# Statistics, slot lists and counts rearranged on VectorE, low token parts made on GpSimd, in a fused attention and mixture-of-experts kernel

## What was changed

In the code of VectorE the statistics of block s + 2 stand near the end of round s, ahead of `keys(s + 1, 0)`, where those of block s + 1 stood at the start of round s; the second half of the one-hot table and the addition to the index list stand later in the round. The running count `base` is one row instead of five: the sums over the tiles of a block are done by more matmuls in `ranks`. The low parts of the transposed tokens are computed by GpSimd from a copy in SBUF, which ScalarE writes beside the high part; block 0 keeps the old way. TensorE's `slot_tokens(s - 1)` stands behind the q projections and the second mean square.

```diff
+            def tokens_low(s):                       # gpsimd
+                for c in range(KC):
+                    pool.wait_ge(xhi_ok, KC * s + c + 1)
+                    pool.wait_ge(xall_ok, KC * (s - 1) + c + 1)
+                    g.tensor_tensor(xT_lo[:, c, :], xT_all[:, c, :], xT_hi[:, c, :].bitcast(F32),
+                                    ALU.subtract).then_inc(xlo_ok, 1)
...
+            tokens_low(1)
             with pool.Fori(0, NBLK - 2) as s:
                 outputs_low(s, 0)
                 outputs_low(s, 1)
                 add_residual(s, 0)
                 add_residual(s, 1)
+                tokens_low(s + 2)
...
-            def front(s, banks=xt_banks):
+            def front(s, banks=xt_banks, whole=True):  # scalar
                 for c in range(KC):
                     act.wait_ge(xt_ps, KC * s + c + 1)
                     a.activation(xT_hi[:, c, :], banks[c][:, :], ACT.Copy).then_inc(xhi_ok, 1)
+                    if whole:
+                        a.activation(xT_all[:, c, :], banks[c][:, :], ACT.Copy).then_inc(xall_ok, 1)
...
             def norm_refine(s, chain):               # vector
-                chain.link(v.tensor_tensor(newton[:, :], newton[:, :], var_eps[:, :], ALU.mult))
-                chain.link(v.tensor_scalar(newton[:, :], newton[:, :], -0.5, 1.5, ALU.mult, ALU.add))
-                chain.link(v.tensor_tensor(rstd_x[:, :], rstd_x[:, :], newton[:, :], ALU.mult))
+                chain.link(v.scalar_tensor_tensor(newton[:, :], newton[:, :], -0.5, var_eps[:, :], ALU.mult, ALU.mult))
+                chain.link(v.scalar_tensor_tensor(rstd_x[:, :], newton[:, :], 1.5, rstd_x[:, :], ALU.add, ALU.mult))
...
-                    chain.link(v.tensor_scalar(keep[:, :, :], cum[:, :, :], TOP_P, None, ALU.is_le))
-                    v.tensor_copy(sel[:, :, :], keep[:, :, :]).then_inc(sel_ok, 1)
+                    v.tensor_scalar(sel[:, :, :], cum[:, :, :], TOP_P, None, ALU.is_le).then_inc(sel_ok, 1)
...
             def slots(s, step, chain, bank=rank_bank, s_after=None):
                 if step == 0:
                     dve.wait_ge(rank_ps, s + 1)
-                    for t in range(TT):
-                        chain.link(v.tensor_tensor(base[:, t + 1, :], base[:, t, :],
-                                                   bank[:, TT * NE + t * NE:TT * NE + (t + 1) * NE], ALU.add))
                     v.tensor_tensor(slot[:, :, :], bank[:, 0:TT * NE].rearrange("p (t e) -> p t e", t=TT),
-                                    base[:, 0:TT, :], ALU.add).then_inc(rank_ok, 1)
+                                    base[:, :].unsqueeze(1).to_broadcast([P, TT, NE]), ALU.add)
+                    chain.link(v.scalar_tensor_tensor(keep[:, :, :], cum[:, :, :], TOP_P,
+                                                      from_end[:, :].unsqueeze(2).to_broadcast([P, TT, NE]),
+                                                      ALU.is_gt, ALU.mult))
+                    v.tensor_tensor(base[:, :], base[:, :], bank[:, TT * NE:(TT + 1) * NE], ALU.add).then_inc(rank_ok, 1)
                     return
-                chain.link(v.tensor_scalar(keep[:, :, :], keep[:, :, :], -1.0, 1.0, ALU.mult, ALU.add))
-                chain.link(v.tensor_tensor(keep[:, :, :], keep[:, :, :],
-                                           from_end[:, :].unsqueeze(2).to_broadcast([P, TT, NE]), ALU.mult))
...
             def round_of(...):                       # vector
-                if not last:
+                if first:
                     norm_stats(s + 1, chain)
...
-                if not first:
-                    one_hot(s - 1, 1)
                 masked_scores(s, 6)
                 state(s, 1)
                 masked_scores(s, 7)
-                for c in range(KC):
-                    tokens_low(s + 1, c)
+                if not first:
+                    one_hot(s - 1, 1)
+                slots(s, 0, chain)
+                slots(s, 1, chain, s_after=None if first else s)
+                head_norm(s, 0, chain)
+                queries(s + 1, 0)
                 if not first:
                     add_indices(s - 1)
-                slots(s, 0, chain)
-                slots(s, 1, chain)
-                head_norm(s, 0, chain)
-                queries(s + 1, 0)
+                if more:
+                    norm_stats(s + 2, chain)
                 keys(s + 1, 0)
                 head_norm(s, 1, chain)
...
             def ranks(s, bank=rank_bank):            # tensor
-                mm(bank[:, 0:TT * NE], before[:, :], chosen, start=True, stop=True)
-                mm(bank[:, TT * NE:2 * TT * NE], ones_bf[:, :], chosen, start=True, stop=True).then_inc(rank_ps, 1)
+                mm(bank[:, 0:TT * NE], before[:, :], chosen, start=True, stop=True, skip_group_check=True)
+                for t in range(1, TT):
+                    mm(bank[:, t * NE:TT * NE], ones_bf[:, :], chosen[:, 0:(TT - t) * NE], start=False, stop=True,
+                       skip_group_check=True)
+                for t in range(TT):
+                    last = mm(bank[:, TT * NE:(TT + 1) * NE], ones_bf[:, :], chosen[:, t * NE:(t + 1) * NE], start=False,
+                              stop=True, skip_group_check=True)
+                last.then_inc(rank_ps, 1)
...
             def round_of(s, first, last):            # tensor
-                if not first and not last:
-                    slot_tokens(s - 1)
                 if not last:
                     ranks(s)
                 mean_squares(s, 0)
...
                 pe.wait_ge(xlo_ok, KC * s + 2 * KC)
+                pe.wait_ge(xall_ok, KC * s + KC)
                 project(q_banks[0][1], 1, 0).then_inc(proj_ps, 1)
                 project(q_banks[0][0], 0, 0).then_inc(proj_ps, 1)
                 mean_squares(s, 1)
+                if not first:
+                    slot_tokens(s - 1)
                 pe.wait_ge(rank_ok, s + 1)
```

More of the change, by code:

```diff
@@ L134, in build @@
         w_lo = [sb("w_lo0", [P, WE], F32R)]
-        base = sb("base", [P, TT + 1, NE])
+        base = sb("base", [P, NE])
         from_end = sb("from_end", [P, TT])
@@ L197, in build @@
         oh_rhs = sb1("oh_rhs", [P, TT * NE, 2, NT // P], BF16)
+        xT_all = sb1("xT_all", [P, KC, BLK])
         ph1.close()
@@ L244, in build @@
         names = ("small_in vo_in natural masks counts feat_ok fused_ps fused_ok split_ok setup_dve setup_act "
-                 "x_in xn_ok xt_ps xhi_ok xlo_ok lg_ok proj_ps t2_ok qk_ok qz_ok xstat_ok v_ps v_ok kt_ps kt_ok kv_ps kv_ok "
+                 "x_in xn_ok xt_ps xhi_ok xall_ok xlo_ok lg_ok proj_ps t2_ok qk_ok qz_ok xstat_ok v_ps v_ok kt_ps kt_ok kv_ps kv_ok "
                  "s_ps s_ok pv_ps sq_ok ms_ps ro_ok var_ok rs0_ok ln_x_ok ln_o_ok on_ok onhi_ok onlo_ok wo_ps xr_in yout_free y_ok yr_ok "
@@ L252, in build @@
         (small_in, vo_in, natural, masks, counts, feat_ok, fused_ps, fused_ok, split_ok, setup_dve, setup_act,
-         x_in, xn_ok, xt_ps, xhi_ok, xlo_ok, lg_ok, proj_ps, t2_ok, qk_ok, qz_ok, xstat_ok, v_ps, v_ok, kt_ps, kt_ok, kv_ps, kv_ok,
+         x_in, xn_ok, xt_ps, xhi_ok, xall_ok, xlo_ok, lg_ok, proj_ps, t2_ok, qk_ok, qz_ok, xstat_ok, v_ps, v_ok, kt_ps, kt_ok, kv_ps, kv_ok,
          s_ps, s_ok, pv_ps, sq_ok, ms_ps, ro_ok, var_ok, rs0_ok, ln_x_ok, ln_o_ok, on_ok, onhi_ok, onlo_ok, wo_ps, xr_in, yout_free, y_ok, yr_ok,
@@ L363, in _ @@
                    allow_small_or_imprecise_dtypes=True)
-            g.memset(base[:, :, :], 0.0)
+            g.memset(base[:, :], 0.0)
             g.memset(yout[:, 0, 0:1], 0.0).then_inc(yout_free, DMA)
@@ L657, in _ @@
             fused_hi(1)
-            front(0, S)
+            front(0, S, False)
             fused_hi(2)
@@ L833, in choose @@
                     chain.link(v.tensor_reduce(cum[:, :, :], c_gt[:, :, :, :], axis=X_AXIS, op=ALU.add))
-                    chain.link(v.tensor_scalar(keep[:, :, :], cum[:, :, :], TOP_P, None, ALU.is_le))
-                    v.tensor_copy(sel[:, :, :], keep[:, :, :]).then_inc(sel_ok, 1)
+                    v.tensor_scalar(sel[:, :, :], cum[:, :, :], TOP_P, None, ALU.is_le).then_inc(sel_ok, 1)
                     if not first:
                         dve.wait_ge(wtab_in, DMA * s)
-                    v.tensor_tensor(wgt[:, :, :], pr[:, :, :], keep[:, :, :], ALU.mult).then_inc(w_ok, 1)
@@ L840, in slots @@
-            def slots(s, step, chain, bank=rank_bank):
+                    v.scalar_tensor_tensor(wgt[:, :, :], cum[:, :, :], TOP_P, pr[:, :, :], ALU.is_le, ALU.mult).then_inc(w_ok, 1)
+            def slots(s, step, chain, bank=rank_bank, s_after=None):
                 if step == 0:
                     dve.wait_ge(rank_ps, s + 1)
-                    for t in range(TT):
-                        chain.link(v.tensor_tensor(base[:, t + 1, :], base[:, t, :],
-                                                   bank[:, TT * NE + t * NE:TT * NE + (t + 1) * NE], ALU.add))
@@ L850, in slots @@
```

(18 more changed lines are left out.)

## The computation

```python
xn = layernorm(x)                                   # no weights
# attention: 16 heads of 16, causal linear attention in chunks of 64 within a sequence
q = (q @ fq1_w.T + fq1_b) * (q @ fq2_w.T + fq2_b)   # k likewise
o = inter_chunk(q, k, v) + intra_chunk(q, k, v)
attn = (o * rsqrt(mean(o * o) + EPS) * norm_w) @ wo.T
# experts: top-p (0.9) selection out of 8, each 256 -> 512 -> 256
probs = softmax(xn @ router_w.T)
w = _top_p_weights(probs, 0.9)                      # kept probabilities, zero elsewhere
for e in range(8):
    out = out + (silu(xn @ gate_w[e].T) * (xn @ up_w[e].T)) @ down_w[e].T * w[:, e:e + 1]
return x + attn + out
```

## Baseline

| what | value |
|---|---|
| median of three runs | 757.32 us (755.45 to 759.44) |
| the profiled execution's own time | 756.91 us |
| its span | 755.2 us |
| TensorE / VectorE / ScalarE / GpSimd busy in the span | 94% / 66% / 54% / 46% |
| one steady round (the stretch 118.82:152.52) | 33.70 us |
| busy in it: TensorE / VectorE / ScalarE / GpSimd | 32.39 / 28.57 / 19.60 / 5.95 us |
| granted TensorE clock in it | 1.00 |
| TensorE's wait for kv in it | 0.61 us |
| the stretch 300:755, experts: TensorE busy | 436.22 us of 455.00 |

### Its profile

How to read it: one execution, slowest core, us unless ns; L and a number is a source line. 1 busy time by engine, 2 the same in 40 slices (tenths; PEclk the granted TensorE clock), 3 DMA queues, 4 the chain that set the end, 5 groups by cost and what they waited for, 6 DMA issues and landing times.

```text
span 755.2 us, 19635 instructions
## 1 busy us (share of the span) xinstructions
PE 710.8 (94%) x6616; PEld 659.5 (87%) x6617; DVE 498.3 (66%) x1149; ACT 405.8 (54%) x923; POOL 345.3 (46%) x371
## 2 busy tenths in 40 slices
PE   8899999999999966799999999999999999999992
PEld 7778777777778755799999999999999999999992
DVE  5879788887979795455755755655755656655651
ACT  4455656575655643455654645655645655645551
POOL 3002111212213331266666666666666666666663
PEclk9999999999999997999999999999999999999997
DMA  4412131211212230643643633544633634543332
GB/s 145 137 30 78 38 112 31 81 56 56 56 56 60 52 72 16 184 97 59 138 72 56 146 65 59 137 63 60 143 63 63 140 59 88 113 63 56 64 62 30
DMA packets 51860, 59.58 MB, mean 79 GB/s; under 512 B 9344, under 2 KB 48256, under 8 KB 51840
## 3 DMA queue, kind: packets, MB, share of 16 engines
q0 software_dynamic: 19776, 27.16, 22.6%
q1 hardware_dynamic: 32064, 32.16, 14.4%
HBM read 37.15 MB, written 22.15 MB: 79 GB/s over the span
## 4 chain that ended last, share of the span: by engine, by line
PE 72%; DVE 15%; issue 6%; ACT 3%; DMA 1%; SPq 1%; DVEq 0%; POOL 0%; ACTq 0%; POOLq 0%
PE ring L1124 10%; PE ring L1125 10%; PE ring L1126 10%; PE A L1124 8%; PE A L1125 8%; PE A L1126 8%; DVE s_sb L802 4%; PE S L1126 3%; PE S L1125 3%; PE S L1124 3%; PE A L1356 3%; PE ring L1197 3%; DVE oh_lo L868 2%; PE ring L1170 1%; PE A L1212 1%
## 5 line engine op out<-in xcount | busy, mean ns | idle before, releaser
L473 POOL DMA_INDIRECT out<-ybuf,s_idx x98 | 161.6, 1649 | 62.8 <-POOL s_idx L469 45.6
L457 POOL DMA_INDIRECT xg<-gather_table,g_idx x100 | 100.4, 1004 | 88.4 <-issue 60.4
L1099 DVE TENSOR_TENSOR h_lo<-h,h_hi 128x256 fp32r<-128x256 f32 x196 | 83.7, 427 | 79.5 <-ACT h_hi L725 79.5
L725 ACT ACTIVATE h_hi<-h 128x256 fp32r<-128x256 f32 x196 | 81.9, 418 | 64.9 <-DVE h L1095 57.4
L1124 PE MATMUL ring<-w_hi,h_hi 128*128 128x256 f32 x392 | 113.8, 290 | 2.5 <-DVE h_lo L1099 2.5
L1124 PE MATMUL A<-gT_hi,w_hi 128*128 128x256 f32 x392 | 110.1, 281 | 1.6 <-DVE gT_lo L1068 1.6
L1125 PE MATMUL A<-gT_lo,w_hi 128*128 128x256 f32 x392 | 109.8, 280 | 0.0
L1126 PE MATMUL A<-gT_hi,w_lo 128*128 128x256 f32 x392 | 109.7, 280 | 0.0
L1126 PE MATMUL ring<-w_hi,h_lo 128*128 128x256 f32 x392 | 109.5, 279 | 0.0
L1125 PE MATMUL ring<-w_lo,h_hi 128*128 128x256 f32 x392 | 109.4, 279 | 0.0
L373 POOL TENSOR_TENSOR on_lo<-on,on_hi 128x512 fp32r<-128x512 f32 x15 | 19.4, 1292 | 142.1 <-ACT on_hi L534 142.1
(11 more groups left out here) (223 smaller groups left out, 2055.2 us busy)
## 6 DMA issues: line engine op xcount, KB each, us to landing
w_raw<-wffn SPq DMA_DIRECT2D x72, 192.0 KB
xa<-x SPq DMA_DIRECT2D x8, 512.0 KB, 4.7
gather_table<-xna SPq DMA_DIRECT2D x8, 512.0 KB, 3.2
xr<-x SPq DMA_DIRECT2D x8, 512.0 KB, 4.2
out<-yout SPq DMA_DIRECT2D x8, 512.0 KB
out<-ybuf,s_idx POOLq DMA_INDIRECT x104, 3.9
xg<-gather_table,g_idx POOLq DMA_INDIRECT x100
w_raw<-wqk_nat SPq DMA_DIRECT2D x1, 512.0 KB, 5.2
```

The costliest lines, as they stand in the source:

```text
L457: pool.indirect_dma_start(out=xg[:, sub, :], out_offset=None, in_=table, in_offset=bass.IndirectOffsetOnAxis(ap=g_idx[:, sub:sub + 1], axi ...
L473: pool.indirect_dma_start(out=out, out_offset=bass.IndirectOffsetOnAxis(ap=s_idx[:, sub:sub + 1], axis=0), in_=ybuf[:, sub, :], in_offset= ...
L725: a.activation(h_hi[:, ic, :], h[:, ic, :], ACT.Copy).then_inc(hhi_ok, 1)
L1099: v.tensor_tensor(h_lo[:, ic, :], h[:, ic, :], h_hi[:, ic, :].bitcast(F32), ALU.subtract).then_inc(hlo_ok, 1)
```

## Timing with the edit

Change in run time: -0.77%.

The changed kernel takes 751.68 us, the median of twelve runs (747.49 to 755.08), against 757.38 us for the kernel before (twelve runs, 755.45 to 761.31). The ratio is 0.9923 with a 95% interval of 0.9899 to 0.9947: 5.7 us or 0.77% faster. The profiled execution of the changed kernel (747.49 us, span 745.7 us) is the fastest of its twelve, so the difference of the two spans, 9.5 us, overstates the change.

The account below looks back on a forecast made before the run. The prediction took TensorE to bound the attention rounds, busy 32.39 of 33.70 us; its terms, -4.4 + 1.7 - 1.0 = -3.7 us on 757.3, gave 753.6 us, range 749.5 to 758.0.

Parts of the forecast that it names:

- the wait for kv: TensorE's 0.61 us gap in each steady attention round; claimed to stay, since its matmuls end only as kv begins.
- nearly free: Statistics moved into VectorE's 2.07 us wait for k; k may come up to 0.5 us late without holding the scores.
- the lg wait: TensorE's 0.70 us gap before the logits copy, six times; claimed to go, with about 0.1 us refill each: minus 4.4 us.
- the sum: Whole-kernel total of the predicted terms: -4.4 for lg, +1.7 for the ranks, -1.0 for the last round, making -3.7 us.
- The ranks: Six more small matmuls on TensorE at 0.035 us each, 0.2 us in each of eight rounds: plus 1.7 us.
- The low parts on GpSimd: Low token parts, 1.29 or 1.75 us each, ready just about when the projection asks; no wait on most rounds.
- The way to the slower side: GpSimd's low parts come 1 us after the projection wants them in seven rounds: plus 3 us, 760.5 us; slower had 0.15.
- The last round: TensorE's 5.1 us wait for oh_rhs; a slot chain with three fewer base additions and shorter selection saves 1 us.

## Looking back

### Why the prediction was right, and which terms were mis-sized

**What bounds.** A round is the work on one of eight blocks of 512 tokens. The prediction took TensorE as the bound of the attention rounds and looked for its gaps. That was right: a middle round went from 33.70 to 32.67 us while TensorE stayed busy for all but 0.6 us of it, and those 0.6 us are the wait for kv, the state of the linear attention, which was forecast to stay and stayed (0.6 us in each round, before and after).

**The main cause.** The time fell because the statistics of the next tokens left the start of VectorE's round, where they held back the copy of the router logits (lg) and with it TensorE, for a place near its end, where VectorE had waited 2.07 us for k. Done alone on the kernel before, this move took a middle round from 33.70 to 32.78 us, the six rounds between k of block 1 and k of block 7 from 201.75 to 196.97 us and the time to 0.9930 of before (0.9900 to 0.9959); the whole change measured 32.67 us, 196.05 us and 0.9923. With the statistics alone put back in the changed kernel, the six rounds took 200.13 us. So the move is worth 4.1 to 4.8 of the 5.7 us that the rounds gained. It was nearly free, as forecast: k starts 0.03 us behind the statistics, and from its end to the scores 0.6 us are left, as before.

**What the forecast left out of the cause.** The prediction put the lg wait down to the statistics alone. With them put back in the changed kernel the wait was 0.3 us a round and not 0.7, and the round 33.34 us. In the kernel before VectorE also waits 0.40 us for rstd_o of the second head norm, just ahead of the statistics, and in that kernel it doesn't. That the mean square behind rstd_o now stands ahead of the slot list's matmuls (`slot_tokens`, 1.1 us) on TensorE fits, but was not tried alone.

**The mis-sized term.** The prediction gave the lg wait 0.70 us and 0.1 us of refill in six rounds, 4.4 us in all. The gap was worth 0.96 us a round. Between the value matmul before it and the second one behind it the starts lie 1.21 us apart (121.96 to 123.17) where undisturbed ones take 0.24 us; this is from the kernel before:

```profile
121.96 0.28 PE L1126 MATMUL A<-wvr_hi,xT_lo 128*128 128x264 f32 x1
122.94 0.39 PE L1124 MATMUL A<-wvr_hi,xT_hi 128*128 128x264 f32 x1 [0.70 <-DVE lg L781]
123.17 0.28 PE L1125 MATMUL A<-wvr_lo,xT_hi 128*128 128x264 f32 x1
```

Another 0.19 us came from a place that TensorE's list of waits did not name. The early masking let the projection behind the transposes of k start sooner. In the kernel before it had begun 0.05 us after the first masking ended (122.81 and 1.22 us make 124.03), and its weight load waited for the masked scores s_sb:

```profile
122.81 1.22 DVE L802 TENSOR_TENSOR s_sb<-ring,causal 128x1024 f32<-128x1024 f32 x1
```

```profile
124.08 0.19 PEld L1124 LDWEIGHTS ring<-xT_hi,wqk_hi 128*128 128x128 f32 x1 [0.16 <-DVE s_sb L802]
```

With the statistics moved alone this weight load waits for nothing. That is 1.15 us a round against the 0.73 us of the sum. The move alone gave back 0.2 us of it at the last scores of the round, where masking came late; in the changed kernel, with fewer small steps ahead on VectorE, this wait was not there.

**The ranks.** Six more small matmuls, which number the chosen tokens, were priced at 0.035 us each, 0.2 us a round. Their stretch on TensorE grew from 0.06 to 0.22 us, so 0.16 us: right.

**A saving that was not in the sum.** The tile `base` lost 128 bytes per partition, so that all later tiles moved, among them the moving operand of the q and k projections. The mean distance of these matmuls, 48 a round, fell from 0.233 to 0.229 us. With 128 unused bytes put back and no instruction changed it was 0.233 us again and the round 0.15 us longer. This about cancels the ranks' cost; with the 0.2 us at the last scores also saved, the whole change ends 0.15 us a round below the statistics alone (196.05 and 196.97 us in six rounds). The sum had nothing of this, so for the forecast this part of the gain is luck.

**The low parts on GpSimd.** The prediction expected them just in time and without a wait on most rounds. They end at 140.41 us and the projection starts at 140.47 us. Its weight load does wait for them, 2.4 us in seven rounds, 0.32 us in a middle one. But with the parts back on VectorE it stands idle for 0.24 us too, and the projection's second matmul starts 1.17 us behind the mean square's first before and after the change, and 1.18 us with the parts back: the wait costs nothing. Two parts take 3.54 us together, as forecast, though not 1.75 us each but 1.27 and 2.31. With the parts back on VectorE the round is 32.66 us in place of 32.67, and the kernel 0.9915 of before. So this part of the change is neutral in the rounds. The way to the slower side that the prediction named, 1 us late in seven rounds, did not come about, though there is no margin left. (Its own terms, -3.7 and 7 us, make plus 3.3, so 760.6 us and not 760.5.)

**The last round.** One microsecond was forecast from the shorter slot chain, and TensorE's wait for oh_rhs, the one-hot table that this chain leads to, fell from 5.1 to 4.1 us. This term was too small all the same: from k of block 7 to the first gathered tokens, which begin the experts' stage, the traces show 2.2 us in all (48.47 to 46.24). Up to the end of the wait for oh_rhs it is 1.48 us (27.72 to 26.24 us from k), of which 0.56 us lie ahead of the ranks, the matmuls that number the chosen tokens (17.48 to 16.92, with the wait for the selection `sel` 0.22 us shorter), and 0.92 us behind them. The other 0.75 us lie in a stretch at mixed clock levels and were not taken apart. The two kernels with the old slot chain end the wait for oh_rhs 27.72 and 27.78 us from k, the four with the new one 26.24 to 26.31, also where the statistics, the low parts or the addresses were put back. So this gain belongs to what those four share: the shorter slot chain and selection, the ranks and the order of the lists. None of these was tried alone.

**The size.** Forecast were 3.7 us, measured 5.7 us with an interval of about 4.0 to 7.6. The traces, without the first round, give 7.9 us. About 2 us between that and the medians stay open. The experts' stage, in which no instruction changed, took 453.0 to 455.8 us in six traces, in no order by the addresses. With one trace of the kernel before it can't be said whether it gave something back or only differs by the run.

### What to carry to other kernels

Where one engine is nearly full, look at what its small waits sit behind on the other engine's list: a long independent piece ahead of a short one that the full engine needs can go into that other engine's own idle time. Here the move of 2 us of statistics gave 4.1 to 4.8 of the 5.7 us that the rounds gained, and taking 1.3 us of low parts off VectorE gave nothing there, since VectorE had idle time in that stretch. The 2.2 us behind the rounds came from other parts of the change. Price a wait by the distance of undisturbed starts around it and not by the wait's own row, and check whether the next instruction was also starting just as its operand came.

### What the runs showed of the hardware

**The address of a moving operand.** At the same granted clock of 1.00 the 512-column matmuls of the projections started 0.233 to 0.234 us apart, over ten of them in a row, in three kernels with one set of addresses and 0.228 to 0.230 us in three where the tiles lay 128 bytes lower. The means over five rounds are 0.233 and 0.229 to 0.230 us. The value matmuls, with xT as the stationary operand, kept their 0.121 us, and the weights of the projections did not move. That it is the moving operand's address is inferred from this, as all tiles behind `base` moved together. What in the address matters was not tried.

**VectorE and GpSimd.** The second low part on GpSimd takes up to 2.31 us where others take 1.27 us; it falls together with VectorE's one-hot at 138.06 us, which takes 1.22 us. The other way round, VectorE's first Newton step, an operation on 128x4 elements, takes 0.15 us in round 0 and 0.93 us in the later rounds of the changed kernel (0.15 us in most rounds of the kernel before, where GpSimd isn't at work beside it), and ends as GpSimd's low part does (121.83 and 121.81 us). First VectorE, then GpSimd in the changed kernel:

```profile
120.90 0.93 DVE L778 TENSOR_TENSOR newton<-rstd_x 128x4 f32<-128x4 f32 x1
```

```profile
120.52 1.29 POOL L374 TENSOR_TENSOR on_lo<-on,on_hi 128x512 fp32r<-128x512 f32 x1 [7.86 <-ACT on_hi L545]
```

The Trainium skill, in "SBUF — State Buffer", section "Who interferes with whom", says that a VectorE instruction with two SBUF inputs contends with a GpSimd instruction that reads SBUF, and that whichever comes second is blocked until the first has ended. Both rows agree: the small step lasts just until GpSimd's end. It cost nothing here, since TensorE wasn't waiting on it. The lengthened low part is the one that the projection's weight load waits for.

**The clock in the first round.** In the first round TensorE was granted 0.79 of its clock from 36 to 44 us in four of the six traces and 1.00 in two. The changed kernel and the one that differs only in addresses stand on different sides, and so do two kernels with the same addresses; what decides it isn't known. The traces with the full clock have k of block 1 at 50.33 and 50.44 us, the others at 51.81 to 52.25 us.
